# Where a two-layer attention kernel rounds and turns the second layer's weights

**Profiler page.** The page is one execution under the profiler, slowest core; times in us unless marked ns, Lnnn a source line. Parts: engine busy times, 40 slices in busy tenths (PEclk is TensorE's granted clock), DMA queues, the critical chain, the costliest instruction groups (busy, mean ns, idle before and its releaser), DMA issues.

```text
span 825.1 us, 13094 instructions
## 1 busy us (share of the span) xinstructions
PE 761.5 (92%) x5027; PEld 430.6 (52%) x5027; DVE 566.1 (69%) x1290; ACT 383.9 (47%) x563; POOL 197.3 (24%) x208
## 2 busy tenths in 40 slices
PE   7998999986989999888999999999999999899996
PEld 3533777763745565554444444554455554345434
DVE  3799766751236656677788787777787777897814
ACT  2100434342522332315666657466666566664670
POOL 1277431330651113120040221400505001400000
PEclk8799999999999999999999999999999999999999
DMA  9200200005098630444038264460390820460000
GB/s 300 123 0 0 81 0 2 1 0 184 11 145 152 141 48 10 58 58 87 2 87 94 80 126 57 102 91 2 123 137 2 155 39 1 102 80 14 2 1 14
DMA packets 32477, 55.95 MB, mean 68 GB/s; under 512 B 11572, under 2 KB 20532, under 8 KB 31509
## 3 DMA queue, kind: packets, MB, share of 16 engines
q1 hardware_dynamic: 32408, 55.04, 33.3%
HBM read 42.56 MB, written 12.46 MB: 67 GB/s over the span
## 4 chain that ended last, share of the span: by engine, by line
PE 70%; DVE 15%; POOL 6%; issue 6%; ACT 2%; DMA 1%; SPq 0%; DVEq 0%; POOLq 0%; ACTq 0%
PE ps L1087 12%; PE ps L976 12%; PE ps L1066 9%; PE ps L864 5%; DVE small L1646 4%; PE ps L874 4%; PE ps L796 3%; PE ps L833 3%; PE ps L940 3%; PE ps L920 3%; PE ps L823 2%; POOL r L614 2%; PE ps L752 2%; PE ps L812 1%; PE ps L1048 1%
## 5 line engine op out<-in xcount | busy, mean ns | idle before, releaser
L1646 DVE TENSOR_REDUCE small<-ps 128x1 f32<-128x400 f32 (+1 forms) x512 | 285.8, 572 | 82.0 <-PE ps L976 75.8
L1457 ACT ACTIVATE r<-ps 128x1024 f32<-128x1024 f32 (+1 forms) x208 | 212.4, 1023 | 89.3 <-PE ps L1066 86.2
L976 PE MATMUL ps<-r 96*128 96x400 bf16 (+1 forms) x512 | 170.9, 341 | 13.8 <-DVE small L1646 11.2
L1087 PE MATMUL ps<-r 128*17 128x256 f32 (+1 forms) x1664 | 130.7, 386 | 2.3 <-ACT r L1457 2.0
L1066 PE MATMUL ps<-r 99*128 99x256 bf16 (+1 forms) x832 | 126.0, 273 | 0.0
L976 PEld LDWEIGHTS ps<-r 96*128 96x128 bf16 x512 | 49.6, 97 | 125.9 <-DVE small L1646 92.6
L1066 PEld LDWEIGHTS ps<-r 99*128 99x128 bf16 (+1 forms) x832 | 81.5, 99 | 31.5 <-issue 9.3
L633 POOL TENSOR_TENSOR r<-r 128x400 bf16<-128x400 f32 (+1 forms) x32 | 29.4, 952 | 203.3 <-ACT r L1298 203.3
L920 PE MATMUL ps<-r,hT 128*128 128x512 f32 (+1 forms) x160 | 68.5, 560 | 0.0
L864 PE MATMUL ps<-r,wkvT 128*128 128x400 f32 (+1 forms) x128 | 53.3, 515 | 6.3 <-issue 6.3
L874 PE MATMUL ps<-wkvT,r 128*128 128x256 f32 (+1 forms) x208 | 57.3, 394 | 0.0
(11 more groups left out here) (201 smaller groups left out, 1019.3 us busy)
## 6 DMA issues: line engine op xcount, KB each, us to landing
r<-kscr SPq DMA_DIRECT2D x96, 200.1 KB, 8.6
kscr<-r SPq DMA_DIRECT2D x24, 400.2 KB, 3.7
r<-in_ctx_dram SPq DMA_DIRECT2D x4, 1601.0 KB, 7.3
r<-qscr SPq DMA_DIRECT2D x24, 128.0 KB, 4.8
r<-in_wo_dram SPq DMA_DIRECT2D x1, 2048.0 KB, 12.0
r<-in_gu_dram SPq DMA_DIRECT2D x1, 2048.0 KB, 7.8
qscr<-qpart SPq DMA_DIRECT2D x24, 64.0 KB, 1.7
x<-in_x_dram SPq DMA_DIRECT2D x1, 1024.0 KB, 5.2
```

Of the source, the lines that this page charges most:

```text
L976: mm(bank(ca % 2)[:, 0:m], qst[0:SROWS, h, q0:q0 + P], kst[0:SROWS, s % 2, h % HALF, a:a + m], start=True, stop=True).then_inc(mx_mm, 1)
L1087: last = mm(bank(6)[32 * k:32 * k + VW, 0:LQ], vx[0:n, b % 2, kt, h, :], pr[i % 3][0:n, k * LQ:(k + 1) * LQ], start=kt == 0, stop=kt == KT ...
L1457: fn(pr[i % 3][0:n, :], bank(2 + 2 * (i % 2), 2)[0:n, :], ACT.Exp, scale=SCALE1)\
L1646: v.tensor_reduce(mxc[quad % 2][:, n:n + 1], bank(ca % 2)[:, 0:m], AX_X, ALU.max).then_inc(mx_rdy, 1)
```

**Old kernel.**

| | before |
|---|---|
| time, median of 3 runs | 827.68 us (826.03 to 828.15) |
| profiled execution: time, span | 826.85 us, 825.1 us |
| PE busy | 761.5 us (92%) |
| DVE busy | 566.1 us (69%) |
| ACT busy | 383.9 us (47%) |
| POOL busy | 197.3 us (24%) |
| GpSimd's rotary additions (L614) | 32, 1262 ns each, 40.4 us |
| GpSimd's normalisation (L622) | 16, 1899 ns each, 30.1 us |

**Task.**

```python
# layer 0 attention (16 heads; 64 latent + 64 rotary channels; each query sees 9 keys at most, by seg_id)
q_nope, q_rope = q_c @ W_uq, rope(q_c @ W_qr)
attn = softmax(where(good, scores, NEG)); out = (attn @ v) @ W_o      # x = x + out
# layer 1 attention
def _qdq(x):                      # int8 fake quantisation along the last axis
    s = maximum(max(abs(x), axis=-1, keepdims=True) / 127.0, 1e-08)
    return clip(round(x / s), -127.0, 127.0) * s
q = _qdq(x) @ _qdq(wq).T + bq     # wq, wp: 256 x 256
out = _qdq(o) @ _qdq(wp).T + bp
```

**Patch.** The four roundings go from VectorE's query products to its first four tiles of attention, one after the sums of each tile. TensorE turns both weights into one bank (bank 7) in tile 4 of `values0` and spreads the scales in tile 5; the wait for `x1_rdy`, which frees bank 7, moves ahead of the latent values for all tiles, and ScalarE's copies move along. The load of the first batch's context waits for the turning, and so comes in tile 4.

```diff
-ROUND_AFTER = (5, 11, 17, 23)
+TURN_WEIGHTS = 4
@@ SyncE @@
-            sp.wait_ge(wt_mm, 2)
+            sp.wait_ge(wt_mm, 1)
@@ TensorE @@
-            for m in range(2):
-                pe.wait_ge(wint_rdy, m + 1)
-                if m == 0:
-                    pe.wait_ge(rope_done, 1)
-                tb = bank(6 + m).bitcast(BF16)
-                for c in range(FC):
+            def turn_weights():
+                pe.wait_ge(wint_rdy, 2)
+                tb = bank(7).bitcast(BF16)
+                for m in range(2):
+                    for c in range(FC):
+                        for o in range(FC):
+                            at = ((m * FC + c) * FC + o) * P
+                            last = nc.tensor.transpose(tb[:, at:at + P], (wint, wint2)[m][:, o, c * P:(c + 1) * P],
+                                                       identb[:, :])
+                last.then_inc(wt_mm, 1)
+
+            def spread_scales():
+                for m in range(2):
                     for o in range(FC):
-                        last = nc.tensor.transpose(tb[:, (c * FC + o) * P:(c * FC + o + 1) * P],
-                                                   (wint, wint2)[m][:, o, c * P:(c + 1) * P], identb[:, :])
-                last.then_inc(wt_mm, 1)
-            pe.wait_ge(qb_ev, H)
-            for m in range(2):
-                for o in range(FC):
-                    last = mm(bank(5)[:, m * D + o * P:m * D + (o + 1) * P],
-                              wsc[:, 2 * m + o:2 * m + o + 1].to_broadcast([P, P]), ident[:, :], start=True, stop=True)
-            last.then_inc(sw_mm, 1)
+                        last = mm(bank(7)[:, m * D + o * P:m * D + (o + 1) * P],
+                                  wsc[:, 2 * m + o:2 * m + o + 1].to_broadcast([P, P]), ident[:, :], start=True,
+                                  stop=True)
+                last.then_inc(sw_mm, 1)
@@ values0(t) @@
                     last.then_inc(pt_mm, 1)
+                if t >= 1:
+                    pe.wait_ge(x1_rdy, t)
+                if t == TURN_WEIGHTS:
+                    turn_weights()
+                elif t == TURN_WEIGHTS + 1:
+                    spread_scales()
                 for j in range(2):
                     n = 2 * t + j
                     pe.wait_ge(pt_ev, 4 * t + 2 * j + 2)
                     if n >= 1:
                         pe.wait_ge(pv_ev, n)
-                    elif n == 0:
-                        pe.wait_ge(wt_ev, 2)
...
-                if t >= 1:
-                    pe.wait_ge(x1_rdy, t)
+                if t == TURN_WEIGHTS:
+                    pe.wait_ge(wt_ev, 1)
+                elif t == TURN_WEIGHTS + 1:
+                    pe.wait_ge(sw_ev, 1)
@@ output_weights0 @@
                 pe.wait_ge(ld_vo, 32)
-                pe.wait_ge(wt_ev, 2)
-                pe.wait_ge(sw_ev, 1)
+                pe.wait_ge(qb_ev, H)
+                pe.wait_ge(rope_done, 1)
@@ ScalarE: the two copies of turned weights and the copy of the scales go from ahead of the tiles to @@
+                    if t - 1 == TURN_WEIGHTS:
+                        act.wait_ge(wt_mm, 1)
+                        fn(wintT, bank(7).bitcast(BF16).rearrange("p (m c n) -> p m c n", m=2, c=FC), ACT.Copy)\
+                            .then_inc(wt_ev, 1)
+                    elif t - 1 == TURN_WEIGHTS + 1:
+                        act.wait_ge(sw_mm, 1)
+                        act.wait_ge(ld_w1, 96)
+                        fn(rows[:, 3:5, :], bank(7).rearrange("p (r d) -> p r d", r=2), ACT.Copy).then_inc(sw_ev, 1)
@@ VectorE, query products @@
-                    if n in ROUND_AFTER:
-                        round_weights(ROUND_AFTER.index(n))
@@ VectorE, attention tiles, after the sums @@
+                    if t < 4:
+                        round_weights(t)
```

More of the change, by code:

```diff
@@ L1252, in _ @@
                 fn(qcT[:, hf * 512:(hf + 1) * 512], bank(4 - hf)[0:QC, :], ACT.Copy).then_inc(qc_ev, 1)
[L1253 to L1259, removed]
             for t in range(TILES + 1):
```

**Forecast.** TensorE was taken to bound the query stage once roundings left it, and to set the attention's 12.5 us period. Terms of -10.1, +3.3 and +1.5 us gave -5.3 us, so 822.4 us, range 819.5 to 826.

**Outcome.** New time over old: 0.9901, so faster.

| | before | after |
|---|---|---|
| time, median of 6 runs | 828.62 us (826.03 to 830.76) | 820.38 us (817.48 to 824.84) |
| ratio, with its 95% interval | | 0.9901 (0.9874 to 0.9927) |
| profiled execution: time, span | 826.85, 825.1 us | 820.73, 818.9 us |
| PE, DVE, ACT, POOL busy | 761.5, 566.1, 383.9, 197.3 us | 757.7, 565.7, 383.9, 197.3 us |

The kernel is faster by 8.2 us; by the interval, 6.0 to 10.4 us. VectorE does the same work as before. TensorE's busy time falls by 3.8 us, although it multiplies the same matrices. The two profiled executions are 6.2 us apart by their spans, less than the medians.

What follows compares the result with a forecast made beforehand.

Steps and rivals of the forecast that it cites:

- Scores start 10.1 us earlier: Query stage: without roundings TensorE finishes projections near 75.2 us and starts scores without waiting, 10.1 us earlier.
- A rounding of 3.4 us in the attention, one step blocked: Attention, behind the sums: a rounding takes about 3.4 us, one step blocked behind GpSimd's normalisation, the others short.
- Stalls of 3.3 us: Attention: roundings delay the next tile's maxima; TensorE stalls about 1.2 us first, then three times 0.7 us, 3.3 us.
- Turning and spreading 1.5 us: TensorE work added: turning 0.5 us and spreading 1.0 us; the ScalarE copies hide.
- The sum: Whole kernel: -10.1 + 3.3 + 1.5 = -5.3 us, with later stages only shifting.
- the stated range: Whole kernel time: 819.5 to 826 us around the predicted 822.4 us.
- The way to a slower kernel: Attention: all three long steps blocked, query stage gives back only 7 us: about 832 us; slower by over 0.3%: 0.05.

**Why the direction was right and the gain was forecast too small.**

**The main cause.** The kernel became faster because VectorE no longer rounds weights between the query products. With the four roundings put back there alone, and all else as changed, the kernel took 827.3 us, against 820.4 us for the changed kernel in its own runs and 819.9 us on the same chip, and the stretch from the first projection to the first scores took 49.99 us instead of 41.45 us. In the old stage a 128x256 rounding step took up to 1.30 us beside GpSimd's additions, where it takes 0.29 us with GpSimd idle; four roundings took 16.8 us, and VectorE was busy 41.0 of 43.3 us, while TensorE waited 4.3 us for free banks and ran the matmuls behind two of its waits at a lower granted clock (0.57), which cost 1.8 and 1.7 us more. Done ahead of the products, with GpSimd idle, the four took 7.04 us, and the kernel took 822.8 us; VectorE partly waited for TensorE at that place, so this doesn't tell how much of the gain is the blocked steps alone. The Trainium skill's page "SBUF — State Buffer" (Who interferes with whom) says that a VectorE tensor_scalar in a 2-port mode and a GpSimd instruction exclude each other for the whole instruction, while a VectorE instruction with one SBUF input outside those modes is not held. The traces agree: beside GpSimd the 128x256 tensor_scalar steps end about 0.14 us after a GpSimd instruction does, and the query products, which have one input in PSUM, start every 0.60 us beside GpSimd and without it. A 128x1 tensor_scalar takes 0.15 us in both cases. Which mode a step ran in is not seen in the traces.

**Scores start 10.1 us earlier: right.** The forecast was that TensorE, with 0.87 us a projection (two instructions in the trace), would bound the stage and go into the scores without a wait. Measured from the first projection on: 10.27 us, with 0.86 us a projection. Of these, 8.54 us are the roundings' (the kernel with them put back alone) and 1.73 us are left for the turning and spreading, which no longer stand ahead of the scores.

**A rounding of 3.4 us in the attention, one step blocked: right.** Measured 3.38 us in the first tile and 3.32 us in the next three; its first 128x256 step waited out GpSimd's normalisation (1.96 us), the other two took 0.29 us.

**Stalls of 3.3 us: too much.** The mechanism held (the rounding stands behind the sums, so it delays the next maxima, for which TensorE waits), but its size was off. It was put at 1.2 us for the first tile and 0.7 us for each of the next three; measured were 1.01 and 0.45 us. In the steady tiles the subtraction ended 2.83 us before TensorE needed it. The rounding took 3.32 us, but from the sums to the end of the subtraction it is only 3.14 us more (8.81 instead of 5.67 us), mostly because the maxima now start 0.33 us behind the start of the addition to x, where they started 0.48 us behind it. TensorE starts 0.15 us after the subtraction's end, and 3.14 + 0.15 - 2.83 = 0.46 us is what the period grew by (12.93 instead of 12.48 us). In the first tile the same sum is 3.44 + 0.14 - 2.56 = 1.02 us. With the roundings in VectorE's idle time ahead of the sums, where GpSimd rests, each takes under 1.9 us and the period is 12.48 us again: the place made the stalls, not the load. The kernel's time did not show the gain (819.7 us beside 819.9 us).

**Turning and spreading 1.5 us: nearly right.** 0.45 and 0.89 us, 1.34 us together; the copies are hidden, as said.

**The sum.** Forecast -5.3 us; the measured terms give -6.6 us, of which the oversized stalls are 0.9 us. The medians say -8.2 us (-6.0 to -10.4 us), so the forecast gain lies just below the interval, though the time of 820.4 us lies in the stated range. Of these 8.2 us, 0.9 us come from the kernel before, which the forecast took at 827.7 us (three runs) and which has 828.6 us in six. The traces account for their own 6.2 us (6.60 us to the end of the attention, 0.35 us by an earlier start, 0.75 us lost behind it). The remaining 1.6 us of the medians are in no stage: behind the attention all six profiles have 632.3 to 633.6 us, and the first projection starts at 32.4 to 34.2 us in them, at 33.2 and 32.4 us in the two of the same changed kernel. They lie within the interval and may be scatter, but a second measurement gave 8.1 us again (5.9 to 10.2 us), and their cause stays open. The way to a slower kernel, with all long steps of a rounding blocked in the attention, did not happen: GpSimd runs two long instructions there, and only one was left to block on.

**What to carry to other kernels.**

Small VectorE work costs what the place costs: the same four roundings took 16.8 us beside GpSimd's additions, 13.3 us beside its normalisations, and 7.0 us with GpSimd idle. Placed where VectorE waits for an exponential anyway, they took under 1.9 us each and cost TensorE no wait. So look on the timeline for the place where the engine itself waits. If the work has to stand elsewhere, compare its length with the time between the moment at which the next engine's input is ready and the moment at which it is needed; the overrun is about the price per tile. And where TensorE is fed just in time, a wait costs more than itself if the granted clock falls behind it: 1.92 us of waiting were followed by 1.8 us lost at the lower clock.

**What the runs showed of the hardware.**

TensorE's granted clock fell behind short waits, and not always. Behind a wait of 1.92 us in the old query stage four projection instructions took 3.16 us instead of 1.88 us, with a granted clock of 0.57 over 57 to 61 us, so mostly at the lower of its two levels, half of full speed; behind the 1.86 us before the scores, with the roundings ahead of the products, 1.6 us were lost. Behind a wait of 0.34 us in the same stage it stayed at full speed (1.00 over 65 to 69 us). In the last tile of the attention TensorE waits 1.45 and 0.77 us for GpSimd in every one of these kernels. The clock stayed at full speed there in the old kernel, in both profiles of the changed one and in the one with the roundings put back between the products; in the two with the roundings ahead of the products and in VectorE's gap it fell (0.57 and 0.59), which cost 1.5 and 1.3 us. One profile of each of these two can't tell whether this belongs to the kernel or to the run.

GpSimd's instructions did not grow where they met VectorE's roundings: its additions took 1262 ns each with the roundings between the products and 1263 ns without, its normalisations 1899 and 1898 ns. All of the cost fell on VectorE.
